# Two encoders of a graph network joined into one phase: the second's loads, columns and first scores placed ahead of the first's last layer norm

## Chip, core and metric

The kernel runs on one core of a Trainium2 chip. The metric is the device time of one execution in microseconds. The median of three runs before the change is 1329.77 us (1329.73 to 1330.39).

## What is computed

For each of 16 graphs of 512 nodes with 128 features, two layers run one after the other. Layer 0 is multi-head attention with a mask by relation, followed by an output bias, a residual, a layer norm, a feed-forward net with GELU and a second layer norm. Layer 1 is a graph encoder: two graph attentions in a row, a residual with layer norm, a feed-forward net with ReLU and a last layer norm. In short form:

```python
# layer 0, after attention
x = ln(src + attn_out + bo, g1, beta1)
h = ln(x + gelu(x @ W1 + b1) @ W2 + b2, g2, beta2)
# layer 1
def gat(h, W, a):
    Wh = h @ W
    e = leaky_relu(Wh @ a[:F] + (Wh @ a[F:]).T, 0.2)
    att = softmax(where(adj > 0, e, NEG), axis=1)
    return att @ Wh
y = ln(h + gat(gat(h, W1, a1), W2, a2), g_ln1, b_ln1)
out = ln(y + relu(y @ w_ff1 + b_ff1) @ w_ff2 + b_ff2, g_ln2, b_ln2)
```

## The kernel before

The program is a row of phases. Each phase has its own semaphores and one block of instructions per engine; at its end stand a barrier of all engines, the clearing of the semaphores and a second barrier (`phase`, L44 to L51). The attention phase takes the first part of the execution, `encoder_tail` (L938) does the rest of layer 0 and `gat_encoder` (L1206) does layer 1. There is no planner: the order on each engine is the order in which its function issues the instructions, and engines wait for each other only through semaphores with written-out values. So whatever waits on an engine holds up everything that stands behind it on that engine.

*The tail.* A loop over the 16 batches, written by `batches` (first and last steps peeled, a hardware loop for the ones between). For batch n, GpSimd adds input, bias and attention, VectorE and GpSimd do the first layer norm, TensorE turns it (L1121), then come the feed-forward matmuls (L1156, L1143, L1145) with GELU on ScalarE, and the second layer norm: `measure_last` (statistics, L912 and L917), the root on GpSimd (L925, L927), `apply_last` (L933), `turn_z2` on TensorE, and `take_h` on ScalarE, which writes hT(n) (L1099). The sync engine stores hT(n) to `h_dram` (L1018) once it is ready. For batch 15 there is no other work left beside this second norm: `ff_second(15)`, `turn_z2(14)`, `measure_last(15)`, `apply_last(15)`, `turn_z2(15)`, `take_h(15)` and the store stand at the end of their engines' blocks. Then the sync engine waits until all of h is stored.

*The graph encoder.* Its work for batch n and attention layer l (0 and 1; the text calls them layer 1 and layer 2 of the attention) goes as follows. `scores(n, l)` on TensorE makes a row of scores over all nodes (L1508, two matmul instructions) and W h with a column of scores (L1512, eight). `take_scores` on ScalarE copies these out of PSUM (L1423, L1425, L1429). `join` on VectorE adds row and column with the leaky slope (L1599) and then the mask `neg`, taking the maximum (L1605, L1609). `exps` on ScalarE (L1438) makes E and its sums; the first use of Exp needs a table load. `invert` (L1615) and `scale_wh` on GpSimd (L1371) divide W h by the sums. `gather_first` (L1521, eight matmuls) or `gather_second` (L1532, L1533) on TensorE sums over neighbours. For layer 1 `take_gat` (L1443) copies the result as the input of layer 2. After that come two layer norms and the feed-forward net (L1554, L1456, L1563, L1564), and the result is stored (L1346).

*The start of the graph encoder.* The sync engine issues in this order: `load_hS(0)` (L1312: h(0) as input of the scores), W and a of both attention layers (L1324, L1326), two masks (L1320, 512 KB each), `load_hR(0)` (L1316: h(0) as residual), four loads of bias columns (L1332, L1333), two of rows (L1334, L1335) and the two feed-forward weights (L887, L888, 256 KB each). Then `load_hS(1)` waits until TensorE has done the eight matmuls of `scores(0, 0)`, because there is one buffer hS; it loads 256 KB, as every h does.
TensorE, once W and a are there, turns W (L1491), multiplies it with a (L1495, L1496), ScalarE copies this back as `wa1_rep` and the last column of `w_gat` (L1412, L1415, L1416), and VectorE spreads a over a tile (L1590). The text calls this the columns. Only then follow `scores(0, 0)`, `scores(1, 0)`, `gather_first(0)` and `scores(0, 1)`, and then the steps of `batches`.

PSUM has eight banks. The tail uses four for the feed-forward net (`ff_ps`), two for its second result (`y_ps`), and one each for the two turns (`z1_ps`, `z2_ps`). The graph encoder uses two for score rows (`a_ps`), two for W h (`w_ps`), and four single ones (`o_ps`, `y_ps`, two `f_ps`).

Of the kernel before, what the change touches and what calls it, by code (L numbers as in the profile page):

```python
# [5 lines left out]
F32 = mybir.dt.float32  # L6
BF16 = mybir.dt.bfloat16
# [930 lines left out]
def encoder_tail(nc, B, x, attn_dram, weights, h_dram, consts):  # L938
# [10 lines left out]
    with phase(nc) as (ctx, sems):  # L949
        def sb(name, shape, dt=F32):  # L950
            return ctx.enter_context(nc.sbuf_tensor(name, shape, dt))

        def sem(name):
            return sems.new(name)

        w1_sb, w2_sb = sb("t_w1", [P, F]), sb("t_w2", [P, FC, D])
        bo_rows = sb("t_bo", [P, D])
        cols = sb("t_cols", [P, 5])
        b1_col = sb("t_b1", [P, FC])
        beta1_b2 = sb("t_beta1_b2", [P, 1])  # L960
        x_in = [sb(f"t_x{p}", [P, CH, D]) for p in range(2)]
        attn_in = [sb(f"t_attn{p}", [P, CH, D]) for p in range(2)]
        x_bo = sb("t_x_bo", [P, CH, D])
        res = sb("t_res", [P, CH, D])
        z1, z2 = sb("t_z1", [P, CH, D]), sb("t_z2", [P, CH, D])
        yT = sb("t_yT", [P, N])
        yT_b2 = [sb(f"t_yT_b2{p}", [P, N]) for p in range(2)]
        gT = [sb(f"t_gT{p}", [P, FC, N]) for p in range(2)]
        hT = [sb(f"t_hT{p}", [P, N]) for p in range(2)]
        neg_half = sb("t_neg_half", [P, CH])  # L970
        norm1, norm2 = LayerNorm(ctx, sems, nc, "t1", neg_half), LayerNorm(ctx, sems, nc, "t2", neg_half)

        ff_ps = ctx.enter_context(nc.psum_tensor("t_ff_ps", [P, FC, 512], F32))
        y_ps = [ctx.enter_context(nc.psum_tensor(f"t_y_ps{p}", [P, CH, D], F32)) for p in range(2)]
        z1_ps = ctx.enter_context(nc.psum_tensor("t_z1_ps", [P, 512], F32))
        z2_ps = ctx.enter_context(nc.psum_tensor("t_z2_ps", [P, 512], F32))

        bo_in, w_in, loaded = sem("t_bo_in"), sem("t_w_in"), [sem("t_loaded0"), sem("t_loaded1")]
        waits_passed, bias_ready = sem("t_waits_passed"), sem("t_bias_ready")
        half_ready = sem("t_half_ready")  # L980
        x_bo_ready, res_ready = sem("t_x_bo_ready"), sem("t_res_ready")
        z1_ready, z2_ready = sem("t_z1_ready"), sem("t_z2_ready")
        z1_turned, z2_turned = sem("t_z1_turned"), sem("t_z2_turned")
        yT_b2_ready = sem("t_yT_b2_ready")
        yT_ready, ff_done, gelu_ready, y_done = sem("t_yT_ready"), sem("t_ff_done"), sem("t_gelu_ready"), sem("t_y_done")
        h_ready, h_stored = sem("t_h_ready"), [sem("t_h_stored0"), sem("t_h_stored1")]

        block = ctx.enter_context(nc.Block())

        def batches(eng, step):  # L990

            step(0, 0, 0, f1=False, f2=False)
            step(1, 1, 0, f2=False)
            step(2, 0, 1)
            if B > 6:
                with eng.Fori(0, (B - 6) // 2) as t:
                    for k in range(2):  # L1000
                        step(t * 2 + (3 + k), (1 + k) % 2, t + (1 + k))
            step(B - 3, 1, B // 2 - 2, b3=False)
            step(B - 2, 0, B // 2 - 1, b2=False, b3=False)
            step(B - 1, 1, B // 2 - 1, b1=False, b2=False, b3=False)

        @block.sync
        def _(sp):
            def after(semaphore, value):
                sp.wait_ge(semaphore, value)
                sp.sem_inc(waits_passed, 1)  # L1010

            def load(n, p):
                sp.dma_start(x_in[p][:], x[n].rearrange("(c p) d -> p c d", p=P)).then_inc(loaded[p], 16)
                sp.dma_start(attn_in[p][:], attn_dram[n]).then_inc(loaded[p], 16)

            def store(n, p):
                after(h_ready, n + 1)
                sp.dma_start(h_dram[n], hT[p][:]).then_inc(h_stored[p], 16)  # L1018

            load(0, 0)  # L1020
            sp.dma_start(bo_rows[:], bo.partition_broadcast(P)).then_inc(bo_in, 16)
            for p in range(2):
                sp.sem_inc(h_stored[p], 16)
            with nc.allow_non_contiguous_dma(reason="columns of biases"):
                for k, vec in enumerate((g1, beta1, g2, beta2, b2)):
                    sp.dma_start(cols[:, k:k + 1], vec.rearrange("(p a) -> p a", a=1)).then_inc(w_in, 16)
                sp.dma_start(b1_col[:], b1.rearrange("(f p) -> p f", p=P)).then_inc(w_in, 16)
            feed_forward_loads(sp, w1_sb, w2_sb, W1, W2, w_in)
            load(1, 1)
            after(res_ready, 1)  # L1030
            load(2, 0)

            def step(b, p, m, f1=True, f2=True, b1=True, b2=True, b3=True):
                if b3:
                    after(res_ready, b + 2)
                    load(b + 3, 1 - p)
                if f2:
                    store(b - 2, p)

            batches(sp, step)  # L1040
            store(B - 2, 0)
            store(B - 1, 1)
            for p in range(2):
                after(h_stored[p], 16 * (B // 2 + 1))

        @block.gpsimd
        def _(pool):
            nc.gpsimd.memset(neg_half[:], -0.5).then_inc(half_ready, 1)
            pool.wait_ge(bo_in, 16)

            def add_inputs(n, p, m):

                pool.wait_ge(loaded[p], (m + 1) * 32)
                if not (isinstance(n, int) and n == 0):
                    pool.wait_ge(res_ready, n)
                nc.gpsimd.tensor_tensor(x_bo[:], x_in[p][:],
                                        bo_rows[:].rearrange("p (a d) -> p a d", a=1).broadcast_to([P, CH, D]),
                                        ALU.add).then_inc(x_bo_ready, 1)
                pool.wait_ge(x_bo_ready, n + 1)
                if not (isinstance(n, int) and n == 0):  # L1060
                    pool.wait_ge(z1_ready, n)
                nc.gpsimd.tensor_tensor(res[:], x_bo[:], attn_in[p][:], ALU.add).then_inc(res_ready, 1)

            add_inputs(0, 0, 0)
            pool.wait_ge(w_in, 16 * 8)
            nc.gpsimd.tensor_tensor(beta1_b2[:], cols[:, 1:2], cols[:, 4:5], ALU.add).then_inc(bias_ready, 1)
            pool.wait_ge(half_ready, 1)
            norm1.take_root(pool, 0)
            add_inputs(1, 1, 0)
            norm1.take_root(pool, 1)  # L1070

            def step(b, p, m, f1=True, f2=True, b1=True, b2=True, b3=True):
                if b2:
                    add_inputs(b + 2, p, m + 1)
                    norm1.take_root(pool, b + 2)
                if f1:
                    norm2.take_root(pool, b - 1)
            batches(pool, step)
            norm2.take_root(pool, B - 1)

        @block.scalar
        def _(act):
            act.wait_ge(bias_ready, 1)

            def take_y(n, p):

                act.wait_ge(z1_turned, n + 1)
                if not (isinstance(n, int) and n == 0):
                    act.wait_ge(ff_done, n * FC)
                nc.scalar.activation(yT[:], z1_ps[:], ACT.Identity, scale=cols[:, 0:1], bias=cols[:, 1:2]).then_inc(yT_ready, 1)  # L1090
                if not (isinstance(n, int) and n < 2):
                    act.wait_ge(y_done, n - 1)
                nc.scalar.activation(yT_b2[p][:], z1_ps[:], ACT.Identity, scale=cols[:, 0:1], bias=beta1_b2[:, 0:1]).then_inc(yT_b2_ready, 1)

            def take_h(n, p, before):

                act.wait_ge(z2_turned, n + 1)
                act.wait_ge(h_stored[p], (before + 1) * 16)
                nc.scalar.activation(hT[p][:], z2_ps[:], ACT.Identity, scale=cols[:, 2:3], bias=cols[:, 3:4]).then_inc(h_ready, 1)  # L1099

            take_y(0, 0)

            def step(b, p, m, f1=True, f2=True, b1=True, b2=True, b3=True):
                for f in range(FC):
                    act.wait_ge(ff_done, b * FC + f + 1)
                    if f == 0 and f2:
                        act.wait_ge(y_done, b - 1)
# [629 lines left out]
```

## Time and profile before

| | |
|---|---|
| median of three runs | 1329.77 us |
| profiled execution | 1330.88 us |
| its span, first to last instruction | 1329.1 us |
| TensorE busy | 1178.0 us (89%) |
| VectorE busy | 948.8 us (71%) |
| ScalarE busy | 757.5 us (57%) |
| GpSimd busy | 631.5 us (48%) |

A busy share over the whole span says little here, since the stages differ. What is read is the stretch in question: the timeline (which instruction ran when on each engine, and which releaser ended the idle time before it), the chain of waits (followed back from the end: at each step what had to end for the next to begin), the DMA issues with their time from issue to landing, and windows with the granted clock of TensorE in parts of 2.4 GHz. Times are counted from the start of the span. PE is TensorE, DVE VectorE, ACT ScalarE, POOL GpSimd and SPq the sync engine's queue.

### The profile page before, as it was taken

What the parts mean: (1) busy time and instruction counts of PE and PEld (TensorE: products, weight loads), DVE (VectorE), ACT (ScalarE), POOL (GpSimd) and SP (SyncE); (2) the same over time, 40 slices, a digit from 0 to 9 for tenths busy, and PEclk for the clock granted to TensorE, in tenths of its full rate; (3) what the DMA queues carried; (4) which work ended last, traced back from release to release, by engine and by line L of the source; (5) the groups of instructions that cost most, each with busy time, mean ns of one, the idle gap of its engine ahead of it and who ended that gap; (6) DMA issues with size and microseconds to landing.
All of it is one profiled execution on the core that took longest, in us unless ns stands there. A gap on an engine that the chain in (4) does not pass through costs nothing. (4 is left out here: it accounts for less than half of the span.)

```text
span 1329.1 us, 23544 instructions
## 1 busy us (share of the span) xinstructions
PE 1178.0 (89%) x7244; PEld 600.5 (45%) x7244; DVE 948.8 (71%) x2170; ACT 757.5 (57%) x1129; POOL 631.5 (48%) x464
## 2 busy tenths in 40 slices
PE   5599999999999999999999929999569999999995
PEld 2133333333333333333233206777437767677674
DVE  2588888888888888888888715555267877877852
ACT  2266666667566766666665515555246756656651
POOL 4165656665566656566655425554101333233242
PEclk9999999999999999999999968999779999999998
DMA  4916526553654375347524022221322232223110
GB/s 107 151 42 114 95 95 102 95 101 93 113 87 99 82 134 87 92 89 132 87 80 59 24 76 72 82 85 64 95 80 96 76 107 87 79 95 99 60 48 25
DMA packets 88187, 115.83 MB, mean 87 GB/s; under 512 B 9664, under 2 KB 61248, under 8 KB 88128
## 3 DMA queue, kind: packets, MB, share of 16 engines
q1 hardware_dynamic: 88128, 115.12, 38.5%
q8 instruction: 28, 0.46, 0.1%
q14 instruction: 31, 0.25, 0.1%
HBM read 81.54 MB, written 33.55 MB: 87 GB/s over the span
## 5 line engine op out<-in xcount | busy, mean ns | idle before, releaser
L296 POOL TENSOR_TENSOR masked_f<-probs_f,maskT_f 128x1024 f32<-128x1024 f32 x128 | 272.5, 2129 | 277.1 <-DVE masked_f L516 110.0
L485 DVE TENSOR_REDUCE row_max_f<-nat_ps_f 128x1 f32<-128x512 f32 x512 | 327.1, 683 | 81.6 <-PE nat_ps_f L676 79.1
L390 ACT ACTIVATE probs_f<-st_ps_f 128x1024 f32<-128x1024 f32 x256 | 251.2, 1023 | 85.9 <-PE st_ps_f L689 84.6
L676 PE MATMUL nat_ps_f<-k_stack_f,q_stack_f 96*128 96x512 bf16 x512 | 169.5, 395 | 39.9 <-DVE row_max_f L485 18.0
L516 DVE TENSOR_TENSOR masked_f<-probs_f,maskT_f 128x1024 f32<-128x1024 f32 x128 | 171.9, 1343 | 5.7 <-issue 3.4
L706 PE MATMUL out_ps_f<-masked_f,v_stat_f 128*32 128x512 f32 x1024 | 141.9, 604 | 3.0 <-POOL masked_f L296 3.0
L706 PE MATMUL out_ps_f<-probs_f,v_stat_f 128*32 128x512 f32 x1024 | 137.2, 608 | 0.5
L676 PEld LDWEIGHTS nat_ps_f<-k_stack_f,q_stack_f 96*128 96x128 bf16 x512 | 40.2, 98 | 215.4 <-DVE row_max_f L485 144.3
L689 PE MATMUL st_ps_f<-q_stack_f,k_stack_f 99*128 99x512 bf16 x512 | 135.3, 383 | 0.4
L1438 ACT ACTIVATE g_E<-g_tm,g_neg_top 128x512 f32<-128x512 f32 x128 | 90.6, 710 | 25.1 <-issue 12.1
L1599 DVE SCALAR_TENSOR_TENSOR g_tm<-g_a_ps,g_col,g_a 128x512 f32<-128x512 f32 x128 | 86.8, 741 | 25.3 <-ACT g_col L1425 16.9
L277 POOL TENSOR_SCALAR adj_is_f<-adj_in_f 128x512 bf16<-128x512 int32 x64 | 95.1, 1487 | 5.0 <-DMA adj_in_f<-in_adj 5.0
L1605 DVE CUSTOM_DVE_ANT_0 g_tm<-g_tm,g_neg 128x512 f32<-128x512 f32 x128 | 80.5, 684 | 0.0
L689 PEld LDWEIGHTS st_ps_f<-q_stack_f,k_stack_f 99*128 99x128 bf16 x512 | 47.7, 98 | 61.7 <-issue 15.5
L1521 PE MATMUL g_f_ps<-g_E,g_whs 128*128 128x512 f32 x128 | 62.2, 632 | 9.2 <-POOL g_whs L1371 9.2
L1563 PE MATMUL g_y_ps<-g_w_ff,g_rT 128*128 128x128 f32 x512 | 67.7, 275 | 0.8 <-ACT g_rT L1456 0.8
L362 ACT ACTIVATE q_stack_f<-nat_ps_f 3x1024 bf16<-3x1024 bf16 x32 | 32.5, 1016 | 62.5 <-PE nat_ps_f L642 62.5
L1143 PE MATMUL t_y_ps<-t_w,t_gT 128*128 128x128 f32 x512 | 67.6, 275 | 0.0
L1532 PE MATMUL g_o_ps<-g_whs,g_E 128*128 128x128 f32 x512 | 67.6, 275 | 0.0
L1532 PEld LDWEIGHTS g_o_ps<-g_whs,g_E 128*128 128x128 f32 x512 | 63.5, 192 | 7.2 <-issue 7.2
L1554 PE MATMUL g_f_ps<-g_yT,g_w_ff 128*128 128x512 f32 x128 | 62.3, 621 | 3.1 <-ACT g_yT_b L1451 3.1
L1563 PEld LDWEIGHTS g_y_ps<-g_w_ff,g_rT 128*128 128x128 f32 x512 | 62.3, 192 | 1.6 <-ACT g_rT L1456 1.6
(140 smaller groups left out, 1903.3 us busy)
## 6 DMA issues: line engine op xcount, KB each, us to landing
adj_in_f<-in_adj SPq DMA_DIRECT2D x16, 1024.0 KB, 5.1
g_neg<-neg SPq DMA_DIRECT2D x32, 512.0 KB, 3.4
part<-qk_part_f SPq DMA_DIRECT2D x16, 768.0 KB, 3.3
q_stack_f<-part SPq DMA_DIRECT2D x96, 128.0 KB, 6.3
k_stack_f<-part SPq DMA_DIRECT2D x96, 128.0 KB, 6.9
neg<-neg_out_f SPq DMA_DIRECT2D x16, 512.0 KB, 11.0
x_in_f<-in_x SPq DMA_DIRECT2D x16, 256.0 KB, 2.8
attn<-attn_sb_f SPq DMA_DIRECT2D x16, 256.0 KB, 2.1
```

What stands on the lines that cost most here:

```text
L277: nc.gpsimd.tensor_scalar(adj_is[:, rows], adj_in[:, rows], value, None, op).then_inc(adj_cast, 1)
L296: nc.gpsimd.tensor_tensor(masked[:, u % 2, 2:4, :], probs[:, u % 2, 2:4, :], maskT[p][:, 0, u % CH, :].rearrange("p (a n) -> p a n", a=1). ...
L390: nc.scalar.activation(probs[:, u % 2, 2 * pair:2 * pair + 2, :], st_ps[:, 2 * pair:2 * pair + 2, :], ACT.Exp, scale=SCALE).then_inc(exp_d ...
L485: nc.vector.tensor_reduce(row_max[:, g, k // 2, c:c + 1], nat_ps[:, j, :], AX_X, ALU.max).then_inc(nat_used, 1)
L516: nc.vector.tensor_tensor(masked[:, slot, 2 * pair:2 * pair + 2, :], probs[:, u % 2, 2 * pair:2 * pair + 2, :], maskT[p][:, r, u % CH, :]. ...
L676: nc.tensor.matmul(nat_ps[:, j, :], q_stack[p][0:KROWS, h, c * P:(c + 1) * P], k_stack[p][0:KROWS, h, :], start=True, stop=True).then_inc( ...
L689: last = nc.tensor.matmul(st_ps[:, 2 * pair + i, :], k_stack[p][0:STACK, h, jc * P:(jc + 1) * P], q_stack[p][0:STACK, h, :], start=True, s ...
L706: last = nc.tensor.matmul(out_ps[32 * i:32 * i + 32, :], v_stat[p][:, jc, t, g * HPG + i, :], src[:, i, :], start=(jc == 0 and t == 0), st ...
L1438: nc.scalar.activation(E[l][:, c, :], tm[l][:, c, :], ACT.Exp, bias=neg_top[l][:, c:c + 1], accum_out=sums[l][:, c:c + 1]).then_inc(exp_do ...
L1532: nc.tensor.matmul(o_ps[:, i, :], E[1][:, c, i * P:(i + 1) * P], whs[1][:, c, :], start=(c == 0), stop=False)
L1563: nc.tensor.matmul(y_ps[:, i, :], rT[:, f, i * P:(i + 1) * P], w_ff2_sb[:, f, :], start=(f == 0), stop=False)
L1599: nc.vector.scalar_tensor_tensor(out=tm[l][:, c, :], in0=a_ps[l][:], scalar=col08[l][:, c:c + 1], in1=a02[l][:], op0=ALU.add, op1=ALU.max) ...
```

## The change

`encoder_tail` and `gat_encoder` no longer open phases of their own. A new function `encoders` opens one phase, and each engine runs both functions' instructions in one block, as generators that hand over at `yield`: first the tail up to its first `yield`, then the graph encoder up to its first, then the rest of the tail, then the rest of the graph encoder. GpSimd simply runs one after the other. There is no barrier and no wait for all of h between them.

Where the tail yields: the sync engine after the store of h(13); ScalarE after hT(14); TensorE after `turn_z2(14)`; VectorE ahead of `measure_last(15)`. Where the graph encoder yields: the sync engine after all its first loads, with hS(0) and hR(0) moved to their end behind a wait for the store of h(0); ScalarE after `take_scores(0, 0)`; TensorE after `scores(0, 0)`; VectorE after the copies of a. So on the sync engine the stores of h(14) and h(15) and the wait for them stand ahead of `load_hS(1)`; on TensorE `turn_z2(15)` stands behind `scores(0, 0)`; on ScalarE `take_h(15)` stands between `take_scores(0, 0)` and `exps(0, 0)`; on VectorE the wait for the loads of W and a stands ahead of `measure_last(15)`.

The graph encoder takes its PSUM tiles from the tail's eight banks: `a_ps` and `w_parts` in `ff_ps`, `o_ps` in `z2_ps`, `y_ps` in the second `y_ps`, `f_ps` in `z1_ps` and the first `y_ps`. The turns of W go to `f_ps` instead of `o_ps` and `y_ps`. The SBUF tiles of both stand side by side.

```diff
+def encoders(nc, B, x, attn_dram, tail_weights, h_dram, neg_dram, gat_weights, out, consts):
+    with phase(nc) as (ctx, sems):
+        t_ff_ps, t_y_ps, t_z1_ps, t_z2_ps, h_stored, t_sync, t_gpsimd, t_scalar, t_tensor, t_vector = encoder_tail(
+            nc, ctx, sems, B, x, attn_dram, tail_weights, h_dram, consts)
+        g_sync, g_gpsimd, g_scalar, g_tensor, g_vector = gat_encoder(
+            nc, ctx, sems, B, h_dram, neg_dram, gat_weights, out, consts, (t_ff_ps, t_y_ps, t_z1_ps, t_z2_ps), h_stored)
         block = ctx.enter_context(nc.Block())
+        def in_turn(tail, gat):
+            next(tail)
+            next(gat)
+            next(tail)
+            next(gat)
         @block.sync
         def _(sp):
+            in_turn(t_sync(sp), g_sync(sp))
         @block.gpsimd
         def _(pool):
+            next(t_gpsimd(pool))
+            next(g_gpsimd(pool))
...
 # tail, sync engine
         batches(sp, step)
+        yield
         store(B - 2, 0)
         store(B - 1, 1)
         for p in range(2):
             after(h_stored[p], 16 * (B // 2 + 1))
+        yield
 # tail, ScalarE
         take_h(B - 2, 0, B // 2 - 1)
+        yield
         take_h(B - 1, 1, B // 2 - 1)
 # tail, TensorE
         ff_second(B - 1, 1)
         turn_z2(B - 2)
+        yield
         turn_z2(B - 1)
 # tail, VectorE
         batches(dve, step)
+        yield
         measure_last(B - 1, 1)
         apply_last(B - 1, 1)
...
 # graph encoder, sync engine
-            load_hS(0)
         for l, (w, a) in enumerate(((W1, a1), (W2, a2))):
             sp.dma_start(w_gat[l][:, 0:D], w).then_inc(gat_in, 16)
...
         load_neg(0, 0)
         load_neg(0, 1)
-            load_hR(0)
...
         feed_forward_loads(sp, w_ff1_sb, w_ff2_sb, w_ff1, w_ff2, w_in)
+        sp.sem_inc(out_stored, 16)
+        after(h_stored[0], 32)
+        load_hS(0)
+        load_hR(0)
+        yield
         load_hS(1)
         load_neg(1, 0)
         load_hS(2)
         load_neg(2, 0)
         load_neg(1, 1)
-            sp.sem_inc(out_stored, 16)
 # graph encoder, ScalarE
         take_scores(0, 0)
+        yield
         exps(0, 0)
 # graph encoder, TensorE
         scores(0, 0)
+        yield
         pe.wait_ge(wh_ready[0], 1)
         scores(1, 0)
 # graph encoder, VectorE
         dve.wait_ge(gat_in, 16 * 4)
         for l in range(2):
             nc.vector.tensor_copy(a1_rep[l][:], a_cols[:, l, 0:1].broadcast_to([P, P])).then_inc(rep_ready, 1)
+        yield
...
+    t_ff_ps, t_y_ps, t_z1_ps, t_z2_ps = tail_ps
+    a_ps = [t_ff_ps[:, l, :] for l in range(2)]
+    w_parts = t_ff_ps[:, 2:4, 0:2 * (D + 1)].rearrange("p a (k w) -> p a k w", w=D + 1)
+    o_flat = t_z2_ps[:]
+    o_ps = t_z2_ps[:].rearrange("p (c d) -> p c d", d=D)
+    y_ps = t_y_ps[1]
+    f_ps = [t_z1_ps, t_y_ps[0][:].rearrange("p c d -> p (c d)")]
```

(The comment lines that begin with # name the function that the lines stand in.)

## Rows read from the trace of the kernel before

**Rows 1.** Chain of waits in the graph encoder's loop: start us, us, engine and line.

```profile
1114.70 3.62 PE g_f_ps L1554 x8
...
1129.01 3.45 PE g_f_ps L1521 x8
...
1135.22 3.62 PE g_f_ps L1554 x8
```

**Rows 2.** Chain of waits at the junction of the two encoders.

```profile
960.82 2.07 PE g_a_ps L1508 x2
...
964.95 0.76 DVE g_tm L1599
...
974.74 5.41 PE g_f_ps L1521 x8
980.17 0.61 ACT g_h2T L1443
...
983.16 0.76 DVE g_tm L1599
```

**Rows 3.** Timeline, the tail's end: start us, us, engine, instruction, idle before and releaser.

```profile
942.83 0.60 PE L1121 MATMUL t_z_ps<-ident_f,t_z 128*128 128x128 f32 x4
943.03 0.89 DVE L912 BATCH_NORM_STATS2 stats_t<-t_y_ps 128x6 f32<-128x128 f32 x4 [0.52 <-PE t_y_ps L1145]
...
947.54 1.11 PE L1121 MATMUL t_z_ps<-ident_f,t_z 128*128 128x128 f32 x4 [4.11 <-DVE t_z L933]
948.69 0.78 ACT L1099 ACTIVATE t_hT<-t_z_ps,t_cols 128x512 f32<-128x512 f32 x1 [4.44 <-PE t_z_ps L1121]
```

**Rows 4.** Timeline of the sync engine's queue: DMA issues at the junction.

```profile
939.43 0.33 SPq L1018 DMA_DIRECT2D h<-t_hT  x1
...
949.58 0.33 SPq L1018 DMA_DIRECT2D h<-t_hT  x1
...
953.74 0.42 SPq L1324 DMA_DIRECT2D g_w_gat<-in_L_gnn_W  x1
...
960.52 0.43 SPq L888 DMA_DIRECT2D g_w_ff<-in_L_gnn_w_ff  x1
964.71 0.33 SPq L1312 DMA_DIRECT2D g_hS<-h  x1
```

**Rows 5.** DMA issues, 938 to 966: count, KB each, median us to landing.

```profile
h<-t_hT SPq DMA_DIRECT2D x3, 256.0 KB, 2.0
...
g_w_ff<-in_L_gnn_w_ff SPq DMA_DIRECT2D x2, 256.0 KB, 4.6
...
g_hS<-h SPq DMA_DIRECT2D x1, 256.0 KB, 2.6
```

**Rows 6.** Windows: us, busy time of each engine (PE, PEld, DVE, ACT, POOL), granted clock, DMA share, GB/s.

```profile
947.50:949.00 1.50, 1.11 (x4) 0.71 (x4) 0.00 (x0) 0.31 (x1) 0.00 (x0) 0.50 0.00 0
...
957.50:960.50 3.00, 2.53 (x10) 2.08 (x10) 0.36 (x2) 0.90 (x5) 0.00 (x0) 0.50 0.99 369
...
967.80:971.50 3.70, 3.64 (x10) 2.33 (x10) 2.48 (x9) 1.15 (x3) 0.00 (x0) 0.54 0.08 13
...
974.70:978.00 3.30, 3.26 (x4) 1.51 (x5) 3.30 (x8) 0.60 (x1) 0.13 (x1) 0.51 0.01 2
978.00:980.30 2.30, 2.13 (x5) 0.57 (x3) 1.25 (x5) 0.13 (x1) 0.00 (x0) 0.96 0.05 14
```

**Rows 7.** Timeline of the graph encoder's start.

```profile
957.59 0.36 DVE L1590 COPY g_a_rep<-g_a_cols 128x128 f32<-128x128 f32 x2 [10.11 <-DMA g_a_cols<-in_L_gnn_a]
...
965.33 1.28 ACT L1438 ACT_TABLE_LOAD   x1
...
967.82 1.92 PE L1508 MATMUL g_a_ps<-g_hS,g_wa_rep 128*128 128x512 f32 x2 [3.21 <-DVE g_tm L1599]
...
969.53 1.93 PE L1512 MATMUL g_w_ps<-g_w_gat,g_hS 128*128 128x129 f32 x8
...
970.36 0.72 ACT L1438 ACTIVATE g_E<-g_tm,g_neg_top 128x512 f32<-128x512 f32 x1 [3.74 <-DVE g_neg_top L1609]
```

More of the change, by code:

```diff
@@ L1206, in gat_encoder, with sb, sem @@
-def gat_encoder(nc, B, h_dram, neg_dram, weights, out, consts):
+    def sb(name, shape, dt=F32):
+        return ctx.enter_context(nc.sbuf_tensor(name, shape, dt))
+    def sem(name):
+        return sems.new(name)
+    w1_sb, w2_sb = sb("t_w1", [P, F]), sb("t_w2", [P, FC, D])
+    bo_rows = sb("t_bo", [P, D])
+    cols = sb("t_cols", [P, 5])
+    b1_col = sb("t_b1", [P, FC])
+    beta1_b2 = sb("t_beta1_b2", [P, 1])
+    x_in = [sb(f"t_x{p}", [P, CH, D]) for p in range(2)]
+    attn_in = [sb(f"t_attn{p}", [P, CH, D]) for p in range(2)]
@@ new lines, in sync, with after, load, store @@
+    def sync(sp):
+        def after(semaphore, value):
+            sp.wait_ge(semaphore, value)
+            sp.sem_inc(waits_passed, 1)
+        def load(n, p):
+            sp.dma_start(x_in[p][:], x[n].rearrange("(c p) d -> p c d", p=P)).then_inc(loaded[p], 16)
+            sp.dma_start(attn_in[p][:], attn_dram[n]).then_inc(loaded[p], 16)
+        def store(n, p):
+            after(h_ready, n + 1)
+            sp.dma_start(h_dram[n], hT[p][:]).then_inc(h_stored[p], 16)
+        load(0, 0)
+        sp.dma_start(bo_rows[:], bo.partition_broadcast(P)).then_inc(bo_in, 16)
+        for p in range(2):
+            sp.sem_inc(h_stored[p], 16)
+        with nc.allow_non_contiguous_dma(reason="columns of biases"):
+            for k, vec in enumerate((g1, beta1, g2, beta2, b2)):
+                sp.dma_start(cols[:, k:k + 1], vec.rearrange("(p a) -> p a", a=1)).then_inc(w_in, 16)
+            sp.dma_start(b1_col[:], b1.rearrange("(f p) -> p f", p=P)).then_inc(w_in, 16)
+        feed_forward_loads(sp, w1_sb, w2_sb, W1, W2, w_in)
+        load(1, 1)
+        after(res_ready, 1)
+        load(2, 0)
+        def step(b, p, m, f1=True, f2=True, b1=True, b2=True, b3=True):
+            if b3:
+                after(res_ready, b + 2)
+                load(b + 3, 1 - p)
+            if f2:
+                store(b - 2, p)
+        batches(sp, step)
+        yield
+        store(B - 2, 0)
+        store(B - 1, 1)
+        for p in range(2):
+            after(h_stored[p], 16 * (B // 2 + 1))
+        yield
@@ new lines, in vector, with measure_first, apply_first, measure_last @@
+    def vector(dve):
+        def measure_first(n):
+            dve.wait_ge(res_ready, n + 1)
+            norm1.take_stats(dve, n, res, z1_ready)
+        def apply_first(n):
+            if not (isinstance(n, int) and n == 0):
+                dve.wait_ge(z1_turned, n)
+            norm1.normalise(dve, n, res, z1, z1_ready)
+        def measure_last(n, p):
+            dve.wait_ge(y_done, n + 1)
+            norm2.take_stats(dve, n, y_ps[p], z2_ready)
+        def apply_last(n, p):
+            if not (isinstance(n, int) and n == 0):
+                dve.wait_ge(z2_turned, n)
+            norm2.normalise(dve, n, y_ps[p], z2, z2_ready)
+        for n in range(2):
+            measure_first(n)
+            apply_first(n)
+        def step(b, p, m, f1=True, f2=True, b1=True, b2=True, b3=True):
+            if b2:
+                measure_first(b + 2)
+            if f1:
+                measure_last(b - 1, 1 - p)
+            if b2:
+                apply_first(b + 2)
+            if f1:
+                apply_last(b - 1, 1 - p)
+        batches(dve, step)
+        yield
+        measure_last(B - 1, 1)
+        apply_last(B - 1, 1)
+        yield
@@ L1216, in gat_encoder @@
+    return ff_ps, y_ps, z1_ps, z2_ps, h_stored, sync, gpsimd, scalar, tensor, vector
+def gat_encoder(nc, ctx, sems, B, h_dram, neg_dram, weights, out, consts, tail_ps, h_stored):
     W1, a1, W2, a2, w_ff1, b_ff1, w_ff2, b_ff2, g_ln1, b_ln1, g_ln2, b_ln2 = weights
@@ L1497, in _ @@
-            pe.wait_ge(wa_ready, 4)
-            def scores(n, l, other=None):
-                src = (hS, h2T)[l]
-                if l == 0:
-                    pe.wait_ge(hS_loaded, (n + 1) * 16)
-                else:
-                    pe.wait_ge(h2T_ready, n + 1)
-                if not (isinstance(n, int) and n == 0):
-                    pe.wait_ge(joined[l], n * CH)
-                nc.tensor.matmul(a_ps[l][:], wa1_rep[l][:], src[:], start=True, stop=True).then_inc(a_done[l], 1)
-                if other is not None:
-                    pe.wait_ge(wh_ready[1 - l], other)
-                for c in range(CH):
-                    last = nc.tensor.matmul(w_parts[:, c // 2, c % 2, :], src[:, c * P:(c + 1) * P], w_gat[l][:], start=True, stop=True)
-                last.then_inc(w_done[l], 1)
@@ L1536, in _ @@
-            scores(0, 0)
-            pe.wait_ge(wh_ready[0], 1)
-            scores(1, 0)
-            gather_first(0)
-            scores(0, 1, 2)
-            pe.wait_ge(w_in, 16 * 8)
-            def turn_z(n):
-                pe.wait_ge(z1_ready, n + 1)
-                for c in range(CH):
-                    last = nc.tensor.transpose(o_flat[:, c * P:(c + 1) * P], z1[:, c, :], ident_f[:])
-                last.then_inc(z1_turned, 1)
-            def ff_first(n):
-                pe.wait_ge(yT_ready, 2 * (n + 1))
-                for f in range(FC):
-                    if not (isinstance(n, int) and n == 0 and f < 2):
-                        pe.wait_ge(relu_ready, n * FC + f - 1 if f >= 2 else n * FC)
-                    nc.tensor.matmul(f_ps[f % 2][:], w_ff1_sb[:, f * P:(f + 1) * P], yT[:], start=True, stop=True).then_inc(ff_done, 1)
@@ L1556, in ff_second @@
-            def ff_second(n):
-                pe.wait_ge(relu_ready, (n + 1) * FC)
-                if not (isinstance(n, int) and n == 0):
-                    pe.wait_ge(z2_ready, n)
-                for i in range(CH):
-                    for f in range(FC):
-                        nc.tensor.matmul(y_ps[:, i, :], rT[:, f, i * P:(i + 1) * P], w_ff2_sb[:, f, :], start=(f == 0), stop=False)
-                    last = nc.tensor.matmul(y_ps[:, i, :], yT_b[:, i * P:(i + 1) * P], ident_f[:], start=False, stop=True)
-                last.then_inc(y_done, 1)
```

1055 lines of the change are left out of this document (512 added, 543 removed).

## Prediction, made before the change was run

> **What bounds the kernel now.** I read the chain of waits in order of time first. In the graph encoder's loop it is TensorE alone: the same matmul group returns after 20.5 us, and nothing is waited for in between [rows 1]. What is saved before that loop therefore moves the end by the same amount, as long as the loop is entered with its loads in place. The other place to look is the junction of the two encoders. There the chain is a relay: TensorE starts the first scores at 960.82, VectorE joins them from 964.95, GpSimd's scaled columns release the first gather at 974.74, and its copy lets VectorE start the join of batch 0, layer 2, at 983.16 [rows 2]. Behind that point TensorE soon runs without gaps.
>
> The timeline ahead of the junction shows how late this relay starts. The tail's last matmuls are over at about 942.8. What follows is the last layer norm alone: statistics at 943.03, the turn at 947.54, hT(15) at 948.69 [rows 3]. Then come its store, the barriers, and on the sync engine the graph encoder's loads from 953.74 on [rows 4]. So TensorE has 960.82 - 943.4 = 17.4 us in which it does little. That is the reserve; the question is what ends last in the new order.
>
> **Part by part.**
>
> *Loads.* The sync engine's last issue ahead of the junction that both orders share is the store of h(13) at 939.43 [rows 4]. It then only waits for h(14). The graph encoder's weights, masks and bias columns now go there. Between 953.74 and 960.52 the old kernel starts 15 loads, that is 14 distances of 0.484 us [rows 4]; one of the 15 is hR(0), which now stands at the end. So 14 loads run from 939.9 to 946.2, hS(0) is issued at 946.7 and hR(0) at 947.2. The store of h(14) stands behind them, at about 947.7. That delays nobody: the only one who waits for it is the sync engine itself, after the store of h(15).
>
> When does hS(0) land? A 256 KB load with nothing ahead took 2.6 us; the two feed-forward loads of 256 KB, queued behind masks and columns, took 4.6 [rows 5]. In that stretch the queue moved 369 GB/s at a share of 0.99 [rows 6], so 256 KB cost 0.71 us there. Against the two feed-forward weights (4.6), hS(0) has 256 KB more ahead (0.71) and is issued 0.48 later, and hR(0) no longer stands ahead (0.71 less, but 0.48 of issue less too). The four cancel: 4.6 us, landing at 951.3. The ends are 2.6 (949.3, the backlog gone by then) and 5.3 (952.0, one 256 KB load more). I take 4.6, since w_ff stands directly ahead and is the nearest row.
>
> The Trainium skill, page "DMA: Bandwidth & Descriptors", section "Anatomy of one DMA — SWDGE (gpsimd) path", fits a DMA as about 2.0 us plus its bytes over 436 GB/s, an estimate of 2.6 us for 256 KB. By that rule hS(0) would land at 949.3 and the sum below would be 13.4 us. The trace agrees for the load that stood alone (2.6) and not for those that queued (4.6) [rows 5].
>
> *Columns.* TensorE, ScalarE and VectorE make the score columns from W and a before the tail's last norm. In the old order the copies start 957.59 - 953.74 = 3.85 us after the first load's issue [rows 4, 7], so now at 943.75. TensorE needs 960.82 - 957.59 = 3.2 us from there [rows 2, 7], ready at 947.0, 4.3 us before hS(0). This is free under hS(0). The added wait on VectorE holds back the last statistics (943.03 before, now about 944.1 [rows 3]): 1.1 us on z2(15). It is now turned only after the first scores, and has 954.9 - 948.6 = 6.3 us of slack.
>
> *First scores.* They start when hS(0) lands: 951.3 instead of 960.82, **9.5 us earlier**. TensorE idles ahead of them as it did before the turn at 947.54, which was granted half the clock, 1.2 GHz, after 4.1 us of idling [rows 3, 6]. So they cost what they cost now: VectorE starts 4.13 us after them [rows 2], at 955.4, and Exp follows 970.36 - 964.95 = 5.4 later [rows 2, 7], at 960.9.
>
> *The last turn and h(15), now behind the scores.* Scores take 3.64 us on TensorE (967.82 to 969.53 + 1.93) [rows 7], so they end at 954.9. The turn takes 0.60 at the full clock and 1.11 at half [rows 3]. ScalarE is free at 965.33 - 9.5 = 955.8 [rows 7] and makes hT(15) in 0.78 [rows 3]; the store is issued at 956.7. Exp's table load (1.28) follows at 956.6 and is over by 957.9, hidden behind the join until 960.9.
>
> *Who is late next: hS(1).* It used to be loaded at 964.71, as soon as the scores had read hS [rows 4], with h stored long before. Now the sync engine first waits for the store of h(15): 956.7 + 2.0 = 958.7, then 2.6 for the load [rows 5], so 961.4. The old place of these second scores moves to 967.82 - 9.5 = 958.3; they are **3.1 us late**. They end at 961.4 + 3.64 = 965.0. The first gather can't start before 974.74 - 9.5 = 965.2 anyway, and in the old order TensorE idles 3.28 us ahead of it [rows 2, 7]. So the delay just fits under the wait for the scaled columns and costs nothing; any further microsecond on that way costs one.
>
> *First gather.* Here the delay gives something back. In the old order TensorE starts it after 3.28 us of idling, at 0.51 of the clock, and the full clock comes while it runs [rows 6]: 5.41 us [rows 2], where the same eight matmuls take 3.45 in the loop [rows 1]. In the new order it follows the second scores within 0.2 us. In the row of those scores the clock is 0.54 and begins to rise at its end [rows 6]. I therefore take 3.45 as the nearer value: **1.95 us less**. The other end is 5.41, no gain. The gather ends at 968.7. The join of layer 2 starts 983.16 - 980.17 = 3.0 us after the copy begins [rows 2], at 971.7. VectorE is free by then: the join of batch 1 starts at 961.4 + 4.1 = 965.5 and takes 5.4, until 970.9.
>
> *Rest.* The loop's work and its place in PSUM by bank are the same in another order: nothing. The barrier pair and the clearing of semaphores between the phases lie inside the 17.4 us and are not counted twice. The one at the end now clears more; the whole of the middle one fitted between 951.6 (store landed) and 953.7 [rows 4, 5], so it is worth from -0.5 to +0.5 us, and I take 0.
>
> **Sum.** 983.16 - 971.7 = 11.4 us (9.5 + 1.95, rounded). The profiled execution took 1330.88 us (span 1329.1 and 1.8 around it), and would take 1319.5. The median of the shown runs is 1.1 below the profiled time, which gives **1318.4**.
>
> **Rivals.**
> *A, the queue is empty when hS(0) comes.* With the loads issued at 0.48 us each, the queue may drain: it was full only from 957.5 to 960.5 [rows 6]. Then hS(0) lands after 2.6 us at 949.3 and all else moves with it: 13.4 us, 1316.4. Against it: the feed-forward loads, issued last, took 4.6. Chance 0.12.
> *B, the wait for the stored h(15) takes the barrier's place.* Store and reload stand in line behind the turn. If they land as queued ones do (4.6 each rather than 2.0 and 2.6), the second scores are 4.6 us later and the whole is 11.4 - 4.4 = 7.0 us (1322.8). If only the gather stays at half the clock, it is 9.5 us (1320.3). For it: there is only 0.2 us of slack. Against: behind hS(0) only hR(0) and the store of h(14) follow, 0.71 us each, so the queue is empty by about 952.7. Chance 0.15, mostly at 1320 to 1322.
> *C, it doesn't do what it says.* The order on the engines is changed, but the loads are not earlier, as when the sync engine's issues stall on a full queue. Only the barriers between 951.6 and 953.7 are saved: 1327.7. Against: 15 issues in a row kept 0.484 us [rows 4]. Chance 0.03.
> *D, slower: the clock.* With the new spacing of scores, turn and gather TensorE is granted 1.2 GHz for longer. A step of the loop is 20.5 us of TensorE at full clock [rows 1]; one whole step at half costs up to 20 us more, net 8.6 slower, 1338. It decides once more than 11.4 us of the following work runs at half the clock. Against: in each stretch of the old trace in which TensorE started at 0.5 it rose within that stretch, the last between 974.7 and 980.3 [rows 6]. Chance 0.03.
>
> **How the numbers follow.** The forecast has 0.67, its own range 1317.2 to 1319.8 (hS(0) landing a little earlier or later). The range of 8 in 10 takes in A and most of B: 1316.2 to 1321.8. Measurements of this kernel can tell 0.2% (2.7 us) from no change. Faster by more than that: forecast, A and B, 0.94. Within it: C, 0.03. Slower: D, 0.03.
>
> **What would show it.** Sync engine: hS(0) issued about 6.8 us after the first weight load, landing after 4.6; 2.6 means A. First scores 9.5 us before their old place, counted from the store of h(13). hS(1) issued right when the store of h(15) lands. The first gather's eight matmuls in about 3.5 us at a clock near 1; over 5 us means the clock part is wrong. Steps of 20.5 us in the loop; longer ones at a clock below 0.9 mean D. If GpSimd's columns come after 965.2 on this clock, or second scores end more than 0.2 us after them, the sum shrinks by as much.

## The result and the profile after

The changed kernel takes 1319.03 us (1318.65 to 1320.26, four runs) beside 1329.75 us for the kernel before in the same comparison: a ratio of 0.9928, interval 0.9911 to 0.9944, so 10.7 us less at the medians (7.4 to 11.8). A second comparison in five rounds gave 0.9921 (0.9905 to 0.9936). Forecast were 1318.4 us and 1316.2 to 1321.8. The profiled execution took 1318.65 us with a span of 1316.9, where the kernel before had 1329.1.

The total fits, but its terms have to be read from a common point. Traces of this kernel don't line up: the last work that both orders share, the turn of batch 14 on TensorE (called T0 below, 942.83 before [rows 3]), lies between 940.5 and 943.5 in the 14 traces of this study, whatever the kernel. In the changed kernel's first trace it is this line of TensorE's timeline:

```profile
941.12 0.60 PE L1119 MATMUL t_z_ps<-ident_f,t_z 128*128 128x128 f32 x4
```

In the first pair the 12.2 us between the spans fall into three parts:

| stretch | before | after | less |
|---|---|---|---|
| start to T0 | 942.83 | 941.12 | 1.7 |
| T0 to the join of batch 0, layer 2 | 40.33 | 31.57 | **8.8** |
| from there to the end | 345.94 | 344.21 | 1.7 |

Only the middle one holds the work whose order was changed; the others are looked at below. It was forecast at 11.4.

Chain of waits of the changed kernel at the junction (start, us, engine and line; t_ff_ps and t_z_ps are now the names of the graph encoder's PSUM tiles too):

```profile
946.01 5.31 DMA g_hS<-h
951.46 2.05 PE t_ff_ps L1508 x2
953.51 1.72 PE t_ff_ps L1512 x8
955.23 0.87 PE t_z_ps L1119 x4
956.12 0.79 ACT t_hT L1096
956.98 2.01 DMA h<-t_hT
959.14 2.62 DMA g_hS<-h
961.86 2.05 PE t_ff_ps L1508 x2
963.90 1.72 PE t_ff_ps L1512 x8
965.62 4.06 PE t_z_ps L1521 x8
969.71 0.61 ACT g_h2T L1442
...
972.69 0.76 DVE g_tm L1601
```

This answers to [rows 2], and it is the chain that the prediction named: hS(0), first scores, last turn, h(15), its store, hS(1), second scores, gather. The sizes differ at two places. The first is hS(0). The sync engine's queue (start, us, issue):

```profile
938.10 0.42 SPq L1320 DMA_DIRECT2D g_w_gat<-in_L_gnn_W  x1
...
940.14 1.16 SPq L1317 DMA_DIRECT2D g_neg<-neg  x2
...
943.24 1.09 SPq L1329 DMA_DIRECT2D g_g_rows<-in_L_gnn_g_ln  x1
...
945.32 0.43 SPq L888 DMA_DIRECT2D g_w_ff<-in_L_gnn_w_ff  x1
946.01 0.33 SPq L1309 DMA_DIRECT2D g_hS<-h  x1
```

From the first load to hS(0) it takes 7.9 us where 6.8 were forecast: the pair of masks and the rows of g took longer than in [rows 4]'s stretch, and the step to hS(0) is 0.69. In the two further traces it takes 8.4 us, there with one bias column's issue at 1.5 us. Then hS(0) needs 5.31 us, the far end of the forecast's bounds. Windows of the same stretch (us, busy time of PE, PEld, DVE, ACT, POOL, granted clock, DMA share, GB/s):

```profile
942.00:945.00 3.00, 1.22 (x10) 0.97 (x8) 1.28 (x9) 1.54 (x7) 1.22 (x3) 1.00 0.89 286
945.00:948.00 3.00, 0.00 (x0) 0.00 (x0) 1.37 (x4) 0.00 (x0) 0.03 (x1) 0.69 0.64 110
948.00:951.00 3.00, 0.00 (x0) 0.00 (x0) 0.00 (x0) 0.00 (x0) 0.00 (x0) 0.50 1.00 346
```

The DMA engines' busy share is 0.89, 0.64 and 1.00. From 945 to 948 they move only 110 GB/s: that is where the bias columns and rows pass, in pieces of 4 to 512 bytes. The weights and both h follow at 346 GB/s.

The second place is the first gather. It starts directly behind the second scores, as forecast, but the clock comes up inside it:

```profile
961.00:964.50 3.50, 2.65 (x6) 1.64 (x7) 0.18 (x1) 3.45 (x9) 0.25 (x1) 0.50 0.51 174
964.50:968.00 3.50, 3.50 (x11) 2.23 (x10) 2.07 (x4) 0.70 (x3) 0.94 (x2) 0.69 0.25 75
```

Its eight matmuls take 4.26 us in the timeline (4.34 and 3.92 in two further traces), not 3.45.

The loop is untouched, 20.45 us from one feed-forward group to the next, as in [rows 1]:

```profile
1044.01 1.05 PE t_z_ps L1555 x2
...
1064.46 1.04 PE t_z_ps L1555 x2
```

### The profile page after: what moved, and what is told of

Same layout as the page of the kernel before. It is cut to its first block and busy times, and to the rows that moved or that the text cites. A ratio compares the mean times of both kernels' runs of the same rounds, so it can differ in the third digit from the quotient of the medians.

```text
span 1316.9 us, 23510 instructions
## 1 busy us (share of the span) xinstructions
PE 1171.2 (89%) x7244; PEld 598.2 (45%) x7244; DVE 949.7 (72%) x2170; ACT 757.4 (58%) x1129; POOL 631.5 (48%) x464
## 5 line engine op out<-in xcount | busy, mean ns | idle before, releaser
L1601 DVE SCALAR_TENSOR_TENSOR g_tm<-t_ff_ps,g_col,g_a 128x512 f32<-128x512 f32 x128 | 86.8, 741 | 25.6 <-ACT g_col L1424 17.4
L1564 PE MATMUL t_y_ps<-g_w_ff,g_rT 128*128 128x128 f32 x512 | 67.7, 275 | 0.8 <-ACT g_rT L1455 0.8
L1532 PE MATMUL t_z_ps<-g_whs,g_E 128*128 128x128 f32 x512 | 67.6, 275 | 0.0
L1532 PEld LDWEIGHTS t_z_ps<-g_whs,g_E 128*128 128x128 f32 x512 | 63.5, 192 | 7.2 <-issue 7.2
L1521 PE MATMUL t_z_ps<-g_E,g_whs 128*128 128x512 f32 x128 | 60.6, 617 | 5.9 <-POOL g_whs L1370 5.9
L1564 PEld LDWEIGHTS t_y_ps<-g_w_ff,g_rT 128*128 128x128 f32 x512 | 62.3, 192 | 1.6 <-ACT g_rT L1455 1.6
L925 POOL TENSOR_SCALAR var_g<-mean_var_g 128x4 f32<-128x4 f32 x32 | 6.2, 193 | 117.7 <-DVE mean_var_g L917 116.6
```

What stands on the lines that cost most here:

```text
L1521: last = nc.tensor.matmul(f_ps[0][:], whs[0][:, c, :], E[0][:, c, :], start=(c == 0), stop=(c == CH - 1))
L1532: nc.tensor.matmul(o_ps[:, i, :], E[1][:, c, i * P:(i + 1) * P], whs[1][:, c, :], start=(c == 0), stop=False)
L1564: nc.tensor.matmul(y_ps[:, i, :], rT[:, f, i * P:(i + 1) * P], w_ff2_sb[:, f, :], start=(f == 0), stop=False)
```

## Experiments

The theory: the relay starts when hS(0) lands, and hS(0) lands behind everything issued ahead of it; the late hS(1) is covered and only changes TensorE's clock. The rivals: the barrier itself was the cost, the wait for the stored h(15) costs time, or the bytes ahead of hS(0) decide alone. Distances from T0, in us:

| kernel | first scores | second scores | gather: start, length | join, layer 2 | join to end |
|---|---|---|---|---|---|
| before | 17.99 | 24.99 | 31.91, 5.40 | 40.33 | 345.9 |
| before, again | 17.48 | 24.48 | 31.39, 5.40 | 39.81 | 343.3 |
| after | 10.34 | 20.74 | 24.29, 4.26 | 31.57 | 344.2 |
| after, again | 10.76 | 21.16 | 24.71, 4.34 | 32.08 | 344.3 |
| after, five rounds | 10.82 | 21.10 | 24.70, 3.92 | 31.65 | 344.0 |
| barrier_only | 16.20 | 22.92 | 29.84, 5.23 | 38.09 | 347.7 |
| turn_first | 10.41 | 17.40 | 24.32, 6.09 | 33.44 | 345.1 |
| turn_first_busy | 9.88 | 16.88 | 24.40, 3.60 | 31.02 | 344.1 |
| small_last | 7.04 | 17.04 | 20.93, 3.80 | 27.75 | 343.9 |
| ff_last | 9.05 | 19.36 | 22.94, 4.90 | 30.86 | 347.5 |
| hs_first | 3.18 | 15.08 | 18.64, 3.79 | 25.45 | 344.0 |
| two_hs | 3.18 | 8.40 | 15.33, 5.40 | 23.75 | 348.0 |
| two_hs_busy | 3.18 | 8.40 | 15.32, 3.70 | 22.05 | 347.7 |
| two_hs_busy, five rounds | 3.21 | 8.45 | 16.71, 3.60 | 23.33 | 347.8 |

**Both kernels again** (no edit).

> The kernel before, once more, for a second trace. In the first pair of traces the store of h(13), ahead of anything that the change touches, stood at 939.43 us before and 937.72 after. Theory (chance): the attention phase varies by itself, so this trace has the store of h(13) more than 0.5 us away from 939.43, and the 1.7 us belong to neither kernel. Rival (the change moves it): it stands within 0.3 us of 939.43. Likewise the first matmul group of the last full feed-forward step (5.40 us before, 3.9 us after): if it belongs to the kernel it is above 5 us again; if it is chance it may be 3.9.

> The changed kernel, once more, for a second trace. Chance: the store of h(13) more than 0.5 us away from 937.72. Rival: within 0.3 us. From that store to the first scores 13.7 us in the first trace; theory (the queue of 14 loads sets it): 13.4 to 14.0 again. From that store to the join of layer 2: 35.0, again within 0.5. Last full feed-forward step: about 3.9 us if the clock there belongs to the kernel.

The store of h(13) came at 938.01 in the second trace of the kernel before, 1.4 us from its first place, and T0 in the second one of the changed kernel 2.3 us from its first. So the 1.7 us ahead of T0 in the first pair can't be put down to the change: each kernel varies there by as much. The last feed-forward group but one of the kernel before, from the chain of waits of its first trace, and below it of its second:

```profile
1291.57 5.40 PE g_f_ps L1554 x8
```

```profile
1288.39 3.89 PE g_f_ps L1554 x8
```

The same kernel has both, so the 1.5 us there don't belong to the change alone. The junction repeats within some 0.5 us in each kernel. From the store of h(13) to the first scores the second trace of the changed kernel took 14.2 us, just outside the range expected.

**barrier_only:** one phase, but each engine does the whole tail first; loads in the old order.

```diff
-            next(tail); next(gat); next(tail); next(gat)
+            for _ in tail: pass
+            for _ in gat: pass
...
+        load_hS(0)
         for l, (w, a) in enumerate(((W1, a1), (W2, a2))):
```

> One phase without a barrier between the encoders, but each engine runs the whole tail first and then the whole graph encoder, whose loads stand in their old order with hS(0) first. Theory (the gain is the earlier place of the loads, the barrier is a small part): from the store of h(13) to the first scores 21.4 us in the kernel before; the barriers and clearing between 951.6 and 953.3 are 1.7 us of it, so 19.7 here, and the time is 1.5 to 2.5 us below the kernel before (1327.3 to 1328.3), some 8.5 us above the changed kernel. Rival (the barrier itself was the cost): most of the 10.7 us comes already, under 1322.

The ratio is 0.9986 (0.9973 to 1.0), 1.9 us less at the middle of an interval that reaches no change; first scores at T0+16.2, 1.3 to 1.8 us earlier. By this one trace the barrier pair is worth 40.07 - 38.09 = 2.0 us of the 8.3 at the junction (means of two traces before and three after: 40.07 - 31.77). The rest is the order.

**turn_first:** the tail's last turn and h(15) ahead of the first scores.

```diff
         pe.wait_ge(wa_ready, 4)
+        yield
...
         scores(0, 0)
-        yield
```

(ScalarE likewise, with its yield ahead of `take_scores(0, 0)`.)

> The changed kernel, with the tail's last turn and h(15) ahead of the first scores on TensorE and ScalarE: the store of h(15) no longer waits for the scores, so hS(1) can come as soon as hS is free. Theory of the prediction (the late hS(1) is hidden under the wait for the scaled columns and keeps TensorE's clock up for the first gather): first scores at the same distance from the store of h(13) (13.7 us), second scores some 3 us earlier than in the changed kernel, the first gather starts at the same distance (27.7 us) or at most 0.2 us earlier, after idling, and takes about 5.4 us instead of 4.3: 1 us slower than the changed kernel, about 1320. Rival (the wait for the stored h(15) costs time): the gather starts over 1 us earlier, and the time is 1 to 3 us below the changed kernel.

Its second scores come 3.3 to 3.8 us earlier, at T0+17.4, and its gather starts where it did, at T0+24.3. So in the changed kernel the wait for the stored h(15) is covered, just so, and rival B's wait costs nothing in that order. But the gather is slower than even before, and the join comes 1.4 to 1.9 us later. The ratio, 0.9937 (0.9917 to 0.9957), overlaps those of the changed kernel (0.9921 and 0.9928), so the times don't separate the two. Its timeline on TensorE does, second scores and gather:

```profile
959.77 2.05 PE L1509 MATMUL t_ff_ps<-g_hS,g_wa_rep 128*128 128x512 f32 x2 [3.20 <-DVE g_tm L1601]
966.69 6.09 PE L1522 MATMUL t_z_ps<-g_E,g_whs 128*128 128x512 f32 x8 [3.15 <-POOL g_whs L1370]
```

**turn_first_busy:** the same with matmuls in the gap, to see whether idling is the cause.

```diff
         scores(1, 0)
+        pe.wait_ge(w_in, 16 * 8)
+        for _ in range(4):
+            nc.tensor.matmul(y_ps[:].rearrange("p c d -> p (c d)"), ident_f[:], w_ff1_sb[:], start=True, stop=True)
         gather_first(0)
```

> The kernel turn_first with four more matmuls of 128x512 on TensorE between the second scores and the first gather (about 3.5 us at the full clock, into a PSUM tile that nothing reads before it is written anew): they fill the 3.3 us in which TensorE idles there. Theory (idling ahead of the gather is what brings it to half the clock): the gather starts at T0+24.3 to 24.8 and takes 3.4 to 3.8 us instead of 6.1; the join of layer 2 at T0+31.0 to 31.6 instead of 33.4. Rival (the clock follows something else, such as the matmuls' form or what the other engines do): the gather takes over 5 us again, and the join comes no earlier than T0+33.

Its timeline on TensorE, the added matmuls and the gather:

```profile
962.29 4.13 PE L1542 MATMUL t_y_ps<-g_w_ff,ident_f 128*128 128x512 f32 x8
966.26 3.60 PE L1522 MATMUL t_z_ps<-g_E,g_whs 128*128 128x512 f32 x8
```

With the gap filled by work that nobody needs, the gather takes 3.60 instead of 6.09 us, and the join comes at T0+31.0, ahead of the changed kernel. The granted clock agrees. In turn_first it is 0.50 in the second scores, in the gap and in the first 3 us of the gather, and only then rises. With the matmuls it is 0.86 while they run and 1.00 in the gather. (In the kernel before it stands at 1.00 in the gap from 971.5 to 974.7 and at 0.51 as the gather starts: either way a gather behind the gap starts at half the clock.) That settles the clock part: an empty gap ahead of the gather costs 2.5 us here, and what the late hS(1) "gives back" is that TensorE doesn't idle. The ratio, 0.9929 (0.9912 to 0.9946), overlaps that of turn_first; the times show none of this.

**small_last and ff_last:** the six loads of columns and rows, or the two feed-forward weights, moved behind hR(0).

```diff
-        (loads of cols, b1_col, g2_rows, b2_rows)
         feed_forward_loads(sp, w_ff1_sb, w_ff2_sb, w_ff1, w_ff2, w_in)
...
         load_hR(0)
+        (loads of cols, b1_col, g2_rows, b2_rows)
```

(In ff_last the line `feed_forward_loads` moves instead.)

> The changed kernel, with the six loads of bias columns and rows (130 KB together, but in pieces of 4 to 512 bytes) moved behind hS(0) and hR(0). All distances are from the turn of batch 14, the last work that both orders share (T0); in the changed kernel hS(0) is issued at T0+4.9 and the first scores start at T0+10.3 to 10.8. Theory (each issue and each piece ahead of hS(0) in the queue delays it): six issues less, so issued at about T0+1.5, and the first scores at T0+6.5 to 7.5, 3 to 4 us earlier. Rival (the bytes ahead decide, 1 MB of masks and 512 KB of weights): the first scores at most 1 us earlier.

> The changed kernel, with the two feed-forward weights (512 KB, large pieces) moved behind hS(0) and hR(0). Theory (each issue and each piece ahead delays it): two issues less (0.95 us) and 512 KB less (1.4 us at 369 GB/s), first scores 1.4 to 2.4 us earlier, at T0+8 to T0+9.2. Rival (the bytes decide; the small pieces cost nothing): first scores more than with the small loads moved away. If it is less than 0.5 us, the queue is empty when hS(0) comes and only issues count.

130 KB in six small loads out of the way bring the first scores to T0+7.0 (3.3 to 3.8 us earlier), 512 KB in two large ones to T0+9.05 (1.3 to 1.8 us). The theory's ranges hold for both; the rival that bytes alone decide falls. From the chains of waits of small_last and of ff_last, the issue of hS(0) and its time to landing:

```profile
944.80 5.51 DMA g_hS<-h
```

```profile
945.09 5.02 DMA g_hS<-h
```

Nearly all of the gain is in the issue. Counted from the first weight load, hS(0) is issued after 4.4 us in small_last and 6.9 in ff_last, against 7.9 to 8.4 in the changed kernel. From there it needs 5.51 and 5.02 us, about what it needs in the changed kernel (5.27 to 5.31). So the time that the sync engine spends on the issues ahead decides; the theory's other half, that each piece in the queue delays the landing too, is not shown. In both, what is gained at the first scores appears at the gather to within 0.5 us. The ratios are 0.9909 (0.9889 to 0.9929) and 0.9899 (0.9883 to 0.9916): the times don't show the 3.1 us between the two joins, and in the trace of ff_last the end takes 3.5 us longer.

**hs_first:** hS(0) right behind W and a.

```diff
+        after(h_stored[0], 32)
+        load_hS(0)
         load_neg(0, 0)
         load_neg(0, 1)
```

> The changed kernel, with hS(0) right behind W and a, ahead of masks, columns and weights. Theory (hS(0) is what starts the relay; next late are the score columns): hS(0) lands at T0+1.6, the columns are ready at T0+3.1, the first scores start at T0+3.2 instead of 10.3. The store of h(15) then meets the rest of the loads in the queue and hS(1) comes at about T0+13.7, so the first gather starts at T0+17 instead of 24.3, and the join of layer 2 at T0+24.5 instead of 31.6: 7 us, about 1312 to 1314. Rival (the tail's last norm or the store of h(15) binds instead): first scores as early, but the gather later than T0+20, a gain under 4 us.

First scores at T0+3.18 as forecast, bound by the columns. The gather is at T0+18.6, 1.6 us later than expected: the store of h(15) is now issued at T0+7.0 instead of T0+15.9, with other loads still on their way (hR(0) lands 6.1 us after its issue), and takes long to land; hS(1) behind it does not. From its chain of waits:

```profile
949.89 5.20 DMA h<-t_hT
...
955.24 2.61 DMA g_hS<-h
...
961.70 3.60 PE t_z_ps L1521 x8
```

That is the prediction's rival B, in an order where it does bind: the store takes 5.20 us, not 2.0. The time falls all the same, 0.9886 (0.9869 to 0.9902).

**two_hs:** in addition h(1) in a buffer of its own.

```diff
         load_neg(0, 0)
+        after(h_stored[1], 32)
+        sp.dma_start(hS_b[:], h_dram[1]).then_inc(hS_b_loaded, 16)
         load_neg(0, 1)
...
-        load_hS(1)
+        after(w_done[0], 1)
+        sp.sem_inc(hS_loaded, 16)
```

(`scores(1, 0)` reads hS_b and waits for its semaphore.)

> As hs_first, and h(1) is loaded into a buffer of its own ahead of the second mask, so that the second scores do not wait for the store of h(15). Theory (that wait is what is late next in hs_first): the second scores follow the first join, the gather starts when the scaled columns are there, at T0+15.2, but after idling, so at 5.4 us; join of layer 2 at T0+23.7, about 0.8 us ahead of hs_first. Rival (nothing is late there): same as hs_first, or slower where the clock costs more than the wait.

The join is at T0+23.75 as expected, 1.7 us ahead of hs_first. The ratio, 0.9872 (0.9856 to 0.9889), overlaps that of hs_first: in this trace the end takes 4 us longer (last column).

**two_hs_busy:** with the four matmuls ahead of the gather.

```diff
         scores(1, 0)
+        for _ in range(4):
+            nc.tensor.matmul(y_ps[:].rearrange("p c d -> p (c d)"), ident_f[:], hS_b[:], start=True, stop=True)
         gather_first(0)
```

> The kernel two_hs with the same four matmuls between the second scores and the first gather. Theory: gather at T0+15.3 to 15.7 in 3.4 to 3.8 us instead of 5.4, join of layer 2 at T0+21.9 to 22.4 instead of 23.75, and the time about 1.5 us below two_hs, which would be the fastest of all. Rival as above: 5 us and more, no gain, or a loss of the 0.3 us by which the added work reaches into the gather.

> The fastest order so far in more rounds, beside the changed kernel. Theory by its trace (join of layer 2 at T0+22.05 against 31.8 and, before, 40.1): 9.8 us below the changed kernel and 18 us below the kernel before, a ratio of 0.9860 to 0.9870. Rival (what is gained at the junction is given back later, by clock): 0.988 or above.

> The changed kernel in more rounds beside the kernel before. The traces put the junction 8.2 us shorter on average (two of each kernel, from T0 to the join of layer 2); the first medians differ by 10.7 us. Theory (the junction is all; the rest was chance ahead of T0 and in the granted clock of the last steps): ratio 0.9932 to 0.9944 (7.5 to 9 us), junction again at T0+31.6 to 32.1. Rival (the change also shortens the rest): ratio 0.9925 or below (10 us or more).

In the three rounds the ratio is 0.9876 (0.9844 to 0.9909), with times from 1309.1 to 1318.0 us: the 1.5 us below two_hs that were expected don't show there. The gather takes 3.6 to 3.7 us in both traces. In the second one TensorE was at half the clock already for the second scores (2.05 us for the first two instructions against 1.10) and the added matmuls took 4.87 us against 4.48, so the gather began 1.4 us later and the join, at T0+23.3, missed the range expected: the gain isn't the same each time. In the five rounds 1311.29 us beside 1320.09 for the changed kernel and 1330.79 for the kernel before: 0.9846 (0.9826 to 0.9865) against 0.9921 (0.9905 to 0.9936). The intervals don't touch, so this order beats both kernels, by 8.8 and 19.5 us at the medians.

For the changed kernel the same comparison gives 8.5 to 12.6 us, 10.5 at the middle, where the junction has 8.3. The middle is the rival's (0.9925 or below); the theory's narrower figure (0.9932 to 0.9944) lies at the edge of the interval. What the remaining 2 us are, this study leaves open; the last column of the table is where they may be. The mean granted clock of the executions points that way. It is 0.973 to 0.977 in ten of the changed kernel and 0.966 to 0.976 in 39 of the kernel before, where those at 0.968 or less took 1331.8 to 1334.4 us and those at 0.976 took 1328.5 to 1329.3. That the new order keeps the clock up is not shown by it, as the junction's own stretches at half the clock are in the mean too.

## Why the prediction was right, and where its steps were off

- *What bounds, and that a saving ahead of the loop moves the end:* right. The loop's step is unchanged, and the junction's savings arrive at the end up to the clock of the last steps.
- *Columns free under hS(0), table load hidden, statistics late but with slack:* right. The columns are ready at 944.25, 7.2 us before the first scores (forecast 4.3), the last statistics start 0.7 us late (1.1), and Exp's table load ends at 958.2, 2.8 us before it is needed.
- *Loads and hS(0), the 9.5 us:* mis-sized. hS(0) was to land 8.5 us behind T0; the scores start at 10.3 to 10.8. About 1.0 to 1.5 us of it is in the issues (the pitch of [rows 4] did not hold), 0.7 in the landing: 5.3 us, not 4.6. I let 0.71 us of data and 0.48 of issue cancel as if the landing followed the bytes ahead. ff_last doesn't bear that out: without 512 KB ahead, 1.4 us at the 369 GB/s used there, hS(0) still took 5.02 us to land. Why it takes 5.3 us stays open, and so does what holds up the one issue of 1.1 to 1.5 us. The gain is 7.65 us in the first pair, 7.1 on the means.
- *The fit of the Trainium skill:* by its page "DMA: Bandwidth & Descriptors", section "Anatomy of one DMA — SWDGE (gpsimd) path", 256 KB take an estimated 2.6 us. The section times DMAs that GpSimd issues, while the loads here are the sync engine's. Even so the traces agree for hS(1), alone in the queue (2.62), and for hS(0) in hs_first (2.6, issued early), and not for hS(0) in the changed kernel (5.31). Rival A, which rested on an empty queue, falls.
- *Second scores 3.1 us late, covered:* right, though just: they are 3.4 us late (961.86 instead of 958.46), and the gather starts behind them at 965.41, and the scaled columns are there at 965.29.
- *Gather at full clock, 1.95 us:* that a gather without a gap ahead is faster is shown by turn_first_busy. But the clock was not up at its start: the second scores ran at 0.50 throughout, and the first 2.1 us of the gather at 0.70. It took 3.9 to 4.3 us instead of 3.45, so the term is 1.1 to 1.5 us.
- *Sum:* the junction gave 8.8 us in the first pair and 8.3 on the means, not 11.4. That the total came out within 0.6 us of the forecast is luck: it is owed to some 2 us outside the junction, which the working did not contain (in the first pair of traces 1.7 ahead of T0 and 1.7 at the end). The direction and the range did not depend on them: with 8.3 us alone it would have been 1321.5, inside.
- *C and D:* barrier_only is what C would have looked like, 1.9 us; it did not come. The clock stayed where it was in the loop. The argument against D read [rows 6] too kindly, though: the stretches 947.5 to 949 and 957.5 to 960.5 stand at 0.50 with no rise in them.

## What to carry to other kernels

When loads are moved ahead of a wait, order them by who needs them first: here the tile that started the whole relay stood last, behind small bias columns that are read only later; putting it first brought the join another 6 us forward, and with a second buffer and a filled gap the order gained about as much again as the change. Count the issues ahead of a load as well as their bytes, and compare stages from a common event, since whole runs shift against each other by more than the effects in question. A wait that is covered can even pay, if it brings two stretches of TensorE together; that is then a reason to look for other work for the gap.

## What was not expected of the hardware

From the join of layer 2 to the end all kernels do the same work, yet it took 343.3 to 348.0 us. Most of the difference is TensorE's clock in the last two feed-forward steps, some 1.5 us in each. Here is the first of the two, from the chain of two_hs_busy in the five rounds and then of the changed kernel:

```profile
1272.47 1.68 PE t_z_ps L1565 x2
1274.15 1.71 PE t_y_ps L1565 x2
1275.86 1.15 PE t_z_ps L1565 x2
1277.01 0.86 PE t_y_ps L1565 x2
```

```profile
1280.57 1.12 PE t_z_ps L1555 x2
1281.70 0.86 PE t_y_ps L1555 x2
1282.56 1.04 PE t_z_ps L1555 x2
1283.60 0.86 PE t_y_ps L1555 x2
```

The granted clock is 0.56 over the first two rows of two_hs_busy and 1.00 over all four of the changed kernel. In five of 14 traces both steps ran in part at half the clock (barrier_only, ff_last and the three of two_hs and two_hs_busy), and there the stretch took 347.5 to 348.0 us. In one (the first of the kernel before) one step did, and it took 345.9. In the eight others, among them all three of the changed kernel, none did, and seven of them took 343.3 to 344.3. What decides it was not tried. It is as large as most of the effects measured here, and where it differs between two orders it can hide or double them.
